# The first feed-forward dealt out in pieces over attention passes and the key/value projection, and the first attention unrolled

## The chip, the core and the metric

The kernel runs on one core of a Trainium2 chip. The metric is device time in microseconds (us), the median of several runs. The core has five engines that run side by side and meet at semaphores: TensorE (PE in the rows, with its weight loads as PEld), VectorE (DVE), ScalarE (ACT), GpSimd (POOL) and SyncE (SP), which issues most DMA transfers. TensorE writes into eight banks of PSUM; the other operands lie in SBUF, here one tensor named arena.

## The reference, cut to what matters

Four batches of 256 tokens of width 256 pass through two layers. Each layer is a gated cross-attention on 2048 context rows (layer 0, shared by all batches) or 512 rows per batch (layer 1), and a gated feed-forward.

```python
x = x + tanh(g_xattn[0]) * L0_xattn(layernorm(x), ctx, ...)   # 16 heads of 16, int8-like q, k, v, probabilities; out @ Wp + bp
x = x + tanh(g_ffn[0])   * L0_ffn(layernorm(x), w1, w3, w2)   # ternary weights, silu(x w1) * (x w3), then w2
x = x + tanh(g_xattn[1]) * L1_xattn(layernorm(x), ctx, ...)   # k, v of layer 1 come from the context alone
x = x + tanh(g_ffn[1])   * L1_ffn(layernorm(x), ...)
```

## The kernel before

The program is written engine by engine. Every engine executes its own list in order, and the list is the order of the Python code; there is no scheduler. The stages follow one another on each engine.

*First attention.* 1024 query rows are eight tiles (NT) of 128; with 16 heads (H0) that makes 128 passes (NU), numbered u. In a pass, TensorE computes the scores of one tile and head against 2048 keys as four matmuls of 512 columns in two halves (`scores`, banks 0 to 3). VectorE reads each half (`least`, L1127), scales it into SBUF and takes the least value; GpSimd adds a constant to it (`exponent_bias`, L288); ScalarE takes the exponential (`exps`, L855); SP transposes the result by DMA (L221); TensorE multiplies it with the values in sixteen small matmuls (`values`, L476, banks 6 and 7). TensorE is three passes ahead with the scores and two behind with the values; a half may be written anew once VectorE has read the one of the pass before. `heads_out` (L1135 to L1140) divides eight heads by their sums and writes them to ON. A hardware loop (`Fori`) runs over seven tiles with sixteen passes in its body; the rest stands outside it.

*Key/value projection of layer 1.* Sixteen tiles (NK): per tile four TensorE matmuls in fp32 of 512 columns (L519, L525) and four transposes (L512); the norm of the keys goes through ScalarE (L878), VectorE (L1195, L1203, L1204), GpSimd (L297) and VectorE again (`k1_norm`, L1173). VectorE also makes w1, w3 and w2 ternary here, in nine steps (`ternary`, L1184, L1186, L1188).

*First feed-forward.* It works on one batch at a time, two tiles of rows: ON is brought into columns (L544), multiplied with Wp (`project`, L562), added to x with a LayerNorm (`projected`: L1236, L1238, L1215, L1217, L1218, GpSimd's root L316, L1224), brought into columns, multiplied with w1 and w3 (`hidden`, L575), halved through a tanh on ScalarE (L895), gated on VectorE (`gated_third`, L1252 and L1253), multiplied with w2 (`contract`, L584) and added to x with the LayerNorm for layer 1 (`contracted`, L1244). The second batch's projection is interleaved with the first one's hidden products, and so on, but nothing of this stage starts before the key/value projection has ended.

*Second layer.* Its queries (L630) start when the last columns of the first feed-forward are there. It is written out without a loop.

Of the kernel before, what the change touches and what calls it, by code (L numbers as in the profile page):

```python
# [5 lines left out]
def build_flamingo(nc, x_d, ctxT_d, mask_d, rows_d, cols_d, Wq0_d, Wkv0_d, Wp0_d, w1T_d, w3T_d, w2T_d,  # L6
# [20 lines left out]
    HB = 6  # L27
# [10 lines left out]
    with ctx:  # L38
# [45 lines left out]
        WgT = view(take(NC * INT // 2), [NC, INT], bf16)  # L84
        WuT = view(take(NC * INT // 2), [NC, INT], bf16)
        WdT = view(take(IB * D // 2), [IB, D], bf16)
# [54 lines left out]
        hT = view(r2, [HB, 2 * P])  # L141
        onT = view(r2 + 1536, [NC, 2 * P])
        xnT = view(r2 + 2048, [NC, 2 * P])
        onS = view(r2 + 3584, [2, D])
        xnA, xnB = view(r2 + 2560, [2, D]), view(r2 + 3072, [2, D])

# [21 lines left out]
        def bank(k, dt=f32):  # L168
# [12 lines left out]
        qt_zero = sem("qt_zero")  # L181
        k0_mm, k0_b, k0_deq, k0_hi, k0_r1, k0_mid, k0_lo = (
# [12 lines left out]
        c_on, c_T, c_Ts, c_y, c_yu, c_var, c_rstd, c_xn = (  # L195
            sem(n) for n in ("c_on", "c_T", "c_Ts", "c_y", "c_yu", "c_var", "c_rstd", "c_xn"))
        c_h, c_e, c_g = sem("c_h"), sem("c_e"), sem("c_g")
# [12 lines left out]
        def _(sp):  # L210
# [21 lines left out]
            sp.wait_ge(c_y, 2 * NB)  # L232
# [11 lines left out]
        def _(po):  # L244
# [40 lines left out]

            def exponent_bias(u, h):
# [3 lines left out]
            with po.Fori(0, NT) as tile:  # L290
                for h in range(H0):
                    exponent_bias(tile * H0 + h, h)


            for t in range(NK):
                po.wait_ge(k1_ms, t + 1)
# [5 lines left out]
            def output(b):  # L302
                if b:

                    po.wait_ge(c_T, 2 * b - 1)
                po.tensor_copy(onS, ON[:, 2 * b:2 * b + 2, :]).then_inc(c_on, 1)

            po.wait_ge(o_used, 2 + 2 * NT)
            output(0)
            for n in range(2 * NB):  # L310
                if n % 2 == 1 or n == 0:
                    b = (n + 1) // 2 + 1 if n else 1
                    if b < NB:
                        output(b)
                po.wait_ge(c_var, n + 1)
                po.tensor_tensor(st[:, 232:234], st[:, 230:232], st[:, 128:130], op=ALU.pow).then_inc(c_rstd, 1)  # L316

# [33 lines left out]
        def _(pe):  # L351
# [101 lines left out]
            def scores(u, h, half):  # L453

# [1068 lines left out]
```

## Time and profile before

| | us |
|---|---|
| median of 3 runs (lowest, highest) | 1169.45 (1168.93, 1170.82) |
| profiled execution, its own time | 1170.74 |
| its span in the trace | 1168.9 |
| first to last read of scores by VectorE (passes) | 119.4 to 479.9 |
| key/value projection on TensorE | 487.5 to 560.3 |
| first feed-forward, up to the first query of layer 1 | 560.3 to 662.0 |

The span runs from the first to the last instruction of the profiled execution. The stretches are cut where the trace shows the first instruction of a stage on the engine named. A time of a stretch in the texts below is in us from the start of the span.

### The profile page before, as it was taken

To read this page: it belongs to the slowest core of one execution; us is meant where nothing else is said; L and a number is where in the kernel's file an instruction comes from. 1 tells how busy PE (TensorE), PEld (TensorE's weight loads), DVE (VectorE), ACT (ScalarE), POOL (GpSimd) and SP (SyncE) were. 2 spreads that over 40 slices of the span, in tenths; PEclk is the share of its full clock that TensorE was granted. 3 is DMA by queue.
4 is the path that set the end of the run, shared out by engine and by line. 5 is a ranking of instruction groups with operands and counts; after the bars stand their busy time and mean duration, and the time that the engine had idled before them with its cause. 6 is when DMAs were issued, how large, how long until landed. Compare 5 with 4: busy or idle time off the path is not lost.

```text
span 1168.9 us, 17599 instructions
## 1 busy us (share of the span) xinstructions
PE 965.7 (83%) x5750; PEld 602.6 (52%) x5794; DVE 904.3 (77%) x1787; ACT 638.8 (55%) x1027; POOL 146.6 (13%) x267
## 2 busy tenths in 40 slices
PE   2776787778777786699689789999999999999765
PEld 1544233333333333344577567777777777777433
DVE  5967899999999999575345267878887887788597
ACT  0568677777777777444111155555555555555533
POOL 5420000000000000022100000101001010110022
PEclk8878556565556557699699899999999999999978
DMA  4400799999999999910000300000000000000000
GB/s 144 158 1 1 131 193 186 181 190 185 181 189 185 181 190 185 224 44 0 1 1 1 108 1 1 1 1 1 1 1 1 1 2 1 1 1 1 1 10 28
DMA packets 277659, 85.05 MB, mean 73 GB/s; under 512 B 266848, under 2 KB 274272, under 8 KB 277344
## 3 DMA queue, kind: packets, MB, share of 16 engines
q1 hardware_dynamic: 273712, 78.40, 34.1%
q10 hardware_dynamic: 3888, 5.91, 1.5%
q8 instruction: 31, 0.51, 0.2%
q14 instruction: 28, 0.23, 0.1%
HBM read 16.14 MB, written 1.05 MB: 15 GB/s over the span
## 4 chain that ended last, share of the span: by engine, by line
PE 47%; issue 37%; DVE 6%; POOL 5%; ACT 3%; DMA 1%; POOLq 1%; ACTq 0%; DVEq 0%; SPq 0%
PE PS L674 10%; PE PS L653 9%; PE PS L663 5%; PE PS L630 5%; PE PS L685 5%; PE PS L575 3%; POOL arena L288 2%; PE PS L584 2%; PE PS L641 2%; PE PS L519 1%; PE PS L525 1%; DMA arena<-in_x 1%; ACT arena L788 1%; PE PS L562 1%; POOL arena L297 1%
## 5 line engine op out<-in xcount | busy, mean ns | idle before, releaser
L1127 DVE TENSOR_SCALAR_CACHE_REDUCE arena<-PS,arena 128x1024 f32<-128x1024 f32 x256 | 334.0, 1313 | 18.5 <-PE PS L456 7.9
L855 ACT ACTIVATE arena<-arena 128x2048 int16<-128x2048 f32 x128 | 256.3, 2002 | 95.9 <-POOL arena L288 95.9
L456 PE MATMUL PS<-arena 128*128 128x512 bf16 x472 | 230.2, 579 | 83.5 <-DVE arena L1127 69.6
L938 ACT ACTIVATE arena<-arena 128x512 f32<-128x512 f32 x128 | 92.4, 722 | 171.4 <-DVE arena L1298 171.4
L653 PE MATMUL PS<-arena 128*128 128x512 f32 x256 | 131.9, 597 | 0.0
L456 PEld LDWEIGHTS PS<-arena 128*128 (+1 forms) x512 | 32.9, 108 | 187.2 <-DVE arena L1127 158.1
L674 PE MATMUL PS<-arena 128*128 128x256 f32 x512 | 127.2, 391 | 1.3 <-ACT arena L948 1.3
L476 PEld LDWEIGHTS PS<-arena 128*128 128x128 f16 x2048 | 82.3, 107 | 69.0 <-issue 57.0
L674 PEld LDWEIGHTS PS<-arena 128*128 128x128 f32 x512 | 92.3, 189 | 31.5 <-ACT arena L948 21.4
L1295 DVE SCALAR_TENSOR_TENSOR arena<-PS,arena 128x512 f32<-128x512 f32 x128 | 95.8, 748 | 1.5 <-POOL arena L323 0.8
L323 POOL TENSOR_TENSOR arena<-arena 128x2 f32<-128x2 f32 x64 | 44.6, 698 | 377.5 <-DVE arena L1282 377.5
L1298 DVE TENSOR_REDUCE arena<-arena 128x1 f32<-128x512 f32 x128 | 87.8, 686 | 4.4
L663 PE MATMUL PS<-arena 128*128 128x128 f32 x512 | 79.2, 277 | 5.4 <-DVE arena L1305 5.3
L476 PE MATMUL PS<-arena 128*128 128x16 bf16 x2048 | 77.4, 175 | 6.6 <-DMA arena<-arena 6.6
L948 ACT ACTIVATE arena<-PS 128x512 f32<-128x512 f32 x128 | 74.4, 581 | 1.6 <-PE PS L663 1.6
L288 POOL TENSOR_TENSOR arena<-arena 128x1 f32<-128x1 f32 x128 | 24.5, 191 | 381.3 <-DVE arena L1127 381.3
L663 PEld LDWEIGHTS PS<-arena 128*128 128x128 f32 x512 | 63.6, 150 | 14.3 <-DVE arena L1305 7.9
L630 PE MATMUL PS<-arena 128*128 128x256 f32 x256 | 67.8, 388 | 0.9 <-ACT arena L890 0.7
L630 PEld LDWEIGHTS PS<-arena 128*128 128x128 f32 x256 | 49.5, 194 | 34.6 <-issue 29.4
L685 PE MATMUL PS<-arena 128*128 128x256 f32 x256 | 66.0, 380 | 0.6 <-ACT arena L957 0.6
L1305 DVE TENSOR_SCALAR arena<-arena 128x512 f32<-128x512 f32 x128 | 62.2, 486 | 4.7 <-DVE arena L1304 0.2
L1304 DVE RECIPROCAL arena<-arena 128x1 f32<-128x1 f32 x128 | 20.9, 163 | 45.5 <-ACT arena L938 45.1
(171 smaller groups left out, 1300.9 us busy)
## 6 DMA issues: line engine op xcount, KB each, us to landing
arena<-in_ctxT SPq DMA_DIRECT2D x4, 512.0 KB, 11.1
arena<-arena SPq DMA_TRANSPOSE x128, 4.5
arena<-in_Wq SPq DMA_DIRECT2D x1, 2048.0 KB, 7.6
arena<-in_Wo SPq DMA_DIRECT2D x1, 2048.0 KB, 13.0
arena<-in_x ACTq DMA_DIRECT2D x1, 1024.0 KB, 10.3
arena<-in_Wg SPq DMA_DIRECT2D x1, 1024.0 KB, 5.8
arena<-in_Wu SPq DMA_DIRECT2D x1, 1024.0 KB, 8.3
arena<-in_Wd SPq DMA_DIRECT2D x1, 1024.0 KB, 10.2
```

The costliest lines, as they stand in the source:

```text
L456: last = nc.tensor.matmul(bank(2 * half + n), QT[:, bass.ds(u, 1), :].rearrange("p a b -> p (a b)"), kT[:, (h % H0) // 2, half * 1024 + n ...
L476: last = nc.tensor.matmul(bank(6 + half)[:, at:at + HD0], PT[h % 4][:, kb, :], v0[:, kb, at:at + HD0], start=(kb == 0), stop=(kb == NK - 1))
L630: last = nc.tensor.matmul(bank(0)[:, 0:2 * P], Wq1[:, c, h * HD1:(h + 1) * HD1], xqT[:, b, c, :], start=(c == 0), stop=(c == NC - 1))
L653: nc.tensor.matmul(bank(1 + a), qT1[:, n % 4, a * P:(a + 1) * P], k1T[:, g, b * SE:(b + 1) * SE], start=True, stop=True).then_inc(l_qk, 1)
L663: last = nc.tensor.transpose(bank(3 + j % 2)[:, k * P:(k + 1) * P], sE[:, j % 2, k * P:(k + 1) * P], idf)
L674: last = nc.tensor.matmul(bank(5)[:, 0:2 * P], v1[:, b * (SE // P) + k, g * HD1:(g + 1) * HD1], sP[n % 2][:, k, :], start=(k == 0), stop=( ...
L685: nc.tensor.matmul(bank(6 + a)[:, 0:D], oT1[:, n % 2, a * P:(a + 1) * P], Wo1[:, h, :], start=(h == 0), stop=(h == H1 - 1)).then_inc(l_wo, 1)
L855: nc.scalar.activation(e16[:, h % 4, :], nS[:, h % 2, :], ACT.Exp, bias=nb1[:, h % 2:h % 2 + 1], scale=-1.0, accum_out=sA[:, bass.ds(u, 1) ...
L938: nc.scalar.activation(sE[:, j % 2, :], sS[:, j % 2, :], ACT.Exp, bias=st[:, 260 + j % 4:261 + j % 4], accum_out=st[:, 264 + j % 4:265 + j ...
L1127: V.tensor_scalar(nS[:, h % 2, half * 1024:(half + 1) * 1024], PS[:, 2 * half:2 * half + 2, :].rearrange("p a b -> p (a b)"), nsq[:, bass. ...
L1295: V.scalar_tensor_tensor(out=sS[:, j % 2, :], in0=bank(1 + j % 2), scalar=st[:, k:k + 1], in1=mask[:, a, :], op0=ALU.mult, op1=ALU.add).th ...
L1298: V.tensor_reduce(st[:, 260 + j % 4:261 + j % 4], sS[:, j % 2, :], AX.X, ALU.max, negate=True).then_inc(l_nb, 1)
```

## The change

The first feed-forward is cut into 36 slots per batch (s = 0 to 35), and each slot is given to a step S of one long sequence: batch b has its slot s in step S = 34 + 32 b + s. Steps 0 to 127 are the attention passes; steps 128 to 159 are the sixteen projection tiles, two steps each; six steps follow. So batch 0 lies over passes 34 to 69, batch 3 begins in the second tile of the projection. The four engines take part in a batch one after another: a slot's piece on TensorE is picked up in the next slot by ScalarE and in the one after by VectorE. The pieces use PSUM banks 4 and 5 in the passes, 6 and 7 afterwards. Gating is now done on 256 columns at a time (six per batch, two operations each) instead of 512 (three per batch). The nine ternary steps move into passes 4, 7, ... 28. GpSimd multiplies the bias of the projection with the gate and adds it to the whole of x before the first pass, so that `projected` has no bias addition any more. The buffers of the feed-forward move into space that later holds weights of layer 1. All loops over the passes are written out.

```diff
+            po.tensor_tensor(bp0, bp0, st[:, 4:5].to_broadcast([P, D]), op=ALU.mult).then_inc(x_gb, 1)
+            po.wait_ge(x_gb, 1)
+            po.tensor_tensor(x, x, bp0.unsqueeze(1).to_broadcast([P, NT, D]), op=ALU.add).then_inc(x_bias, 1)
...
+        def ffn0_bank(S, k):
+            return bank(k + (4 if S < NU else 6))
+
+        def ffn0_slots(S):
+            return [(b, S - 34 - 32 * b) for b in range(NB) if 0 <= S - 34 - 32 * b < 36]
...
+            def ffn0(S):
...
+                    if s == 0:
+                        pe.wait_ge(o_used, 2 + 4 * (b + 1))
...
+                        columns(S, ON[:, 2 * b:2 * b + 2, :], on_T)
+                    elif s in (2, 3):
+                        project(S, b, s - 2)
+                    elif s == 8:
...
+                        columns(S, xn, xn_T)
+                    elif 10 <= s < 22:
+                        hidden(S, b, (s - 10) // 2, (w1T, w3T)[s % 2], s % 2)
+                    elif 24 <= s < 28:
+                        contract(S, b, (s - 24) // 2, 3 * (s % 2))
+                    elif s == 34:
...
+                        columns(S, xn, xq_T)
...
+            for u in range(NU):
+                if u == 40:
+                    pe.wait_ge(tern_done, 3)
+                if u >= 2:
+                    values(u - 2)
+                if u + 3 < NU:
+                    scores(u + 3, 0)
+                ffn0(u)
+                if u + 3 < NU:
+                    scores(u + 3, 1)
...
                 last.then_inc(v1_mm, 1)
+                ffn0(NU + 2 * t)
+                ffn0(NU + 2 * t + 1)
                 if t:
                     k1_transposes(t - 1)
             k1_transposes(NK - 1)
+            for S in range(NU + 2 * NK, LAST_SLOT):
+                ffn0(S)
...
+                    if s == 1:
+                        columns(S, b, onT, on_T, on_Ts)
+                    elif s == 9:
+                        columns(S, b, xnT, xn_T, xn_Ts)
+                    elif 12 <= s < 24 and s % 2 == 0:
+                        half_tanh(S, b, (s - 12) // 2)
+                    elif s == 35:
+                        columns(S, b, xqT[:, b, :, :], xq_T, xq_Ts)
+
+            exps(0)
+            for u in range(NU):
+                if u + 1 < NU:
+                    exps(u + 1)
+                ffn0(u)
...
+                    if s == 4:
+                        residual(S, b, 4, pr_y, pr_used)
+                    elif s == 5:
+                        variances(n1_var)
+                    elif s == 7:
+                        normalized(b, n1_rstd, xq_T, b, n1_xn)
+                    elif 13 <= s < 25 and s % 2:
+                        gated(S, b, (s - 13) // 2)
+                    elif s == 28:
+                        residual(S, b, 5, ct_y, ct_used)
+                    elif s == 29:
+                        variances(n2_var)
+                    elif s == 31:
+                        normalized(b, n2_rstd, xn_T, b + 1, n2_xn)
...
+            for u in range(NU):
+                if u + 2 < NU:
+                    least(u + 2, 0)
+                    least(u + 2, 1)
+                if u == 31:
+                    dve.wait_ge(x_bias, 1)
+                if 4 <= u < 31 and u % 3 == 1:
+                    ternary((u - 4) // 3)
+                if u % H0 == 10:
+                    heads_out(u // H0, 0)
+                if u % H0 == 1 and u > H0:
+                    heads_out(u // H0 - 1, 1)
+                ffn0(u)
```

`residual` is one operation from PSUM over both tiles (L1141 of the changed kernel) and two statistics (L1145); `variances` two aggregations (L1150) and an addition (L1152); `normalized` two operations (L1159); `gated` two operations of 256 columns (L1168, L1169).

What stands on TensorE in the loop of the passes before (L476 the value products, L456 the four score matmuls of a pass; the other rows work out addresses):

```order
L476 MATMUL PS<-arena 128x16 x16
L465 REGISTER_ALU
L456 ISA
L456 MATMUL PS<-arena 128x512 x4
L471 REGISTER_ALU
L476 MATMUL PS<-arena 128x16 x16
```

What stands there now in slots 9 to 11 of a batch (L487 the value products, L474 the scores, L515 two hidden products):

```order
L474 MATMUL PS<-arena 128x512 x4
L487 MATMUL PS<-arena 128x16 x16
L474 MATMUL PS<-arena 128x512 x2
L515 MATMUL PS<-arena 128x256 x2
L474 MATMUL PS<-arena 128x512 x2
L487 MATMUL PS<-arena 128x16 x16
L474 MATMUL PS<-arena 128x512 x2
L515 MATMUL PS<-arena 128x256 x2
L474 MATMUL PS<-arena 128x512 x2
```

Two matmuls of 256 columns stand between the two score pairs, and the address rows are gone. In slots 24 to 27 it is three matmuls of the contraction.

On VectorE, the reads of scores (L1107, two per pass) now have operations of the feed-forward between them; slots 28 to 31 and the `heads_out` (L1115 to L1120) that falls there:

```order
L1107 TENSOR_SCALAR arena<-PS,arena 128x1024 x8
L1141 SCALAR_TENSOR_TENSOR arena<-PS,arena 128x512
L1145 BN_STATS arena<-arena 128x6 x2
L1107 TENSOR_SCALAR arena<-PS,arena 128x1024 x2
L1150 BN_AGGR arena<-arena 128x2 x2
L1152 TENSOR_SCALAR arena<-arena 128x2
L1107 TENSOR_SCALAR arena<-PS,arena 128x1024 x4
L1115 TENSOR_SCALAR arena<-arena 128x8
L1117 RECIPROCAL arena<-arena 128x8
L1120 TENSOR_TENSOR arena<-PS,arena 128x128
L1159 TENSOR_SCALAR arena<-arena 128x256 x2
```

Before, the rows between two reads were only those of `heads_out` and the address rows of the loop; the other seven operations stood behind the projection.

## Rows read from the trace of the kernel before

**Rows 1.** First line of the page.

```profile
span 1168.9 us, 17599 instructions
```

**Rows 2.** Windows: busy of PE, PEld, DVE, ACT, POOL; granted clock, DMA share, GB/s.

```profile
119.40:479.90 360.50, 278.04 (x2471) 112.63 (x2508) 344.23 (x557) 266.06 (x254) 24.32 (x127) 0.59 1.00 183
487.50:560.30 72.80, 67.32 (x200) 30.75 (x197) 44.52 (x74) 27.33 (x48) 16.70 (x17) 0.95 0.17 58
560.30:662.00 101.70, 82.60 (x369) 69.37 (x369) 42.02 (x124) 14.01 (x24) 7.37 (x11) 0.90 0.05 15
```

**Rows 3.** Groups of VectorE in the passes: busy, mean ns, idle before and its releaser.

```profile
L1127 DVE TENSOR_SCALAR_CACHE_REDUCE arena<-PS,arena 128x1024 f32<-128x1024 f32 x256 | 334.0, 1313 | 18.5 <-PE PS L456 7.9 <-issue 0.5
```

**Rows 4.** VectorE in order of time at a turn of the loop: start, duration.

```profile
402.11 1.29 DVE L1127 TENSOR_SCALAR_CACHE_REDUCE arena<-PS,arena 128x1024 f32<-128x1024 f32 x1 [0.48 <-PE PS L456]
```

**Rows 5.** TensorE in order of time: passes at half and full clock, pieces at half clock.

```profile
131.11 0.62 PE L476 MATMUL PS<-arena 128*128 128x16 bf16 x16
131.67 1.03 PE L456 MATMUL PS<-arena 128*128 128x512 bf16 x2
132.96 1.03 PE L456 MATMUL PS<-arena 128*128 128x512 bf16 x2 [0.26 <-DVE arena L1127]
254.37 0.60 PE L456 MATMUL PS<-arena 128*128 128x512 bf16 x2 [0.34 <-DVE arena L1127]
562.16 3.78 PE L562 MATMUL PS<-arena 128*128 128x256 f32 x8 [0.69 <-ACT arena L886]
660.16 1.11 PE L544 MATMUL PS<-arena 128*128 128x128 f32 x4 [4.04 <-DVE arena L1224]
```

**Rows 6.** Groups of VectorE in the feed-forward, and two from other stretches.

```profile
L1244 DVE SCALAR_TENSOR_TENSOR arena<-PS,arena 128x512 f32<-128x512 f32 x2 | 1.5, 750 | 11.1 <-PE PS L584 11.1
L1215 DVE BATCH_NORM_STATS2 arena<-arena 128x6 f32 x8 | 3.4, 425 | 0.3
L1217 DVE BATCH_NORM_AGGREGATE arena<-arena 128x2 f32<-128x6 f32 x16 | 2.8, 177 | 0.7
L1218 DVE TENSOR_SCALAR arena<-arena 128x2 f32<-128x2 f32 x8 | 1.4, 169 | 0.3
L1224 DVE TENSOR_SCALAR arena<-arena 128x256 f32<-128x256 f32 x8 | 3.2, 443 | 3.3 <-POOL arena L316 3.3
L1224 DVE TENSOR_SCALAR arena<-arena 128x256 f32 x8 | 2.9, 410 | 3.4 <-POOL arena L316 3.4
L1078 DVE TENSOR_TENSOR arena<-PS,arena 128x256 f32<-128x256 f32 x6 | 2.5, 424 | 0.2
L1184 DVE TENSOR_SCALAR arena<-arena 128x1536 f32<-128x1536 f32 x3 | 3.0, 1013 | 0.0
```

**Rows 7.** TensorE by single microseconds: busy (instructions), granted clock, DMA share, GB/s.

```profile
487.00:488.00 1.00, 0.89 (x17) 0.50 0.00 0
492.00:493.00 1.00, 1.00 (x3) 0.62 1.00 426
493.00:494.00 1.00, 1.00 (x3) 1.00 1.06 451
573.00:574.00 1.00, 1.00 (x6) 0.50 0.06 16
578.00:579.00 1.00, 1.00 (x6) 0.96 0.00 0
```

**Rows 8.** GpSimd's roots and the first query, in order of time.

```profile
556.27 1.01 POOL L297 TENSOR_TENSOR arena<-arena 128x4 f32<-128x4 f32 x1 [2.87 <-DVE arena L1204]
658.56 0.70 POOL L316 TENSOR_TENSOR arena<-arena 128x2 f32<-128x2 f32 x1 [18.49 <-DVE arena L1218]
661.96 2.07 PE L630 MATMUL PS<-arena 128*128 128x256 f32 x4 [0.69 <-ACT arena L890]
```

More of the change, by code:

```diff
@@ L298, in _ @@
                                  st[:, 128:132], op=ALU.pow).then_inc(k1_rk, 1)
[L302 to L316, printed above, removed]
+            for S in range(NU + 2 * NK, LAST_SLOT):
+                ffn0_norms(S)
             def query_norm(n):
@@ L458, in scores, with values @@
                                             start=True, stop=True)
                 last.then_inc(sc_done, 1)
[L461 to L471 removed]
+            def values(u):
+                tile, h = u // H0, u % H0
+                half, at = h // 8, h * HD0
+                pe.wait_ge(dt_done[u % 4], (u // 4 + 1) * 16)
@@ L483, in step @@
-            def step(tile, h, more=True):
-                u = tile * H0 + h
-                if not isinstance(u, int) or u > 1:
-                    values(tile, u - 2, h - 2)
-                if more:
-                    ahead(u + 3, h + 3)
-            step(0, 0)
-            step(0, 1)
-            with pe.Fori(0, NT - 1) as tile:
-                for h in range(2, H0 + 2):
-                    step(tile, h)
-            for h in range(2, H0):
-                step(NT - 1, h, more=(h + 3 < H0))
@@ new lines, in hidden @@
+            def hidden(S, b, j, w, k):
+                if k == 0:
+                    pe.wait_ge(xn_Ts, b + 1)
+                    if j >= 2:
+                        pe.wait_ge(c_g, HB * b + j - 1)
+                for c in range(NC):
+                    last = nc.tensor.matmul(ffn0_bank(S, 1 - j % 2)[:, k * 2 * P:(k + 1) * 2 * P],
+                                            w[:, c, j * P:(j + 1) * P], xnT[:, c, :], start=(c == 0), stop=(c == NC - 1))
+                if k:
+                    last.then_inc(c_h, 1)
@@ new lines, in gated, with ffn0 @@
+            def gated(S, b, j):
+                h = hT[:, j, :]
+                pair = ffn0_bank(S - 2, 1 - j % 2)
+                dve.wait_ge(c_e, HB * b + j + 1)
+                link(V.scalar_tensor_tensor(out=h, in0=h, scalar=1.0, in1=pair[:, 0:2 * P], op0=ALU.add, op1=ALU.mult))
+                V.tensor_tensor(h, pair[:, 2 * P:4 * P], h, op=ALU.mult).then_inc(c_g, 1)
+            def ffn0(S):
+                for b, s in ffn0_slots(S):
+                    if s == 4:
[12 more added lines that the diff above has]
+                        normalized(b, n2_rstd, xn_T, b + 1, n2_xn)
@@ L1255, in ffn0 @@
-            def ffn0(b, n, first=False, last=False):
-                gated_third(b, 0)
-                if not last:
-                    projected(b + 1, 2 * b + 1, 2 * b + 1, (c_T, n))
-                gated_third(b, 1)
-                gated_third(b, 2)
-                contracted(b, 2 * b + (1 if last else 2), 2 * b + (1 if last else 2), None if first else (c_T, n + (1 if last else 2)))
-            projected(0, 0, 0, None)
-            ffn0(0, 2, first=True)
-            before, steps[0], PER_BATCH = steps[0], 0, 12
@@ L1267, in _ @@
-            with dve.Fori(1, NB - 1) as b:
-                steps[1] = (b - 1) * PER_BATCH + before
-                ffn0(b, 3 * b + 1)
-            assert steps[0] == PER_BATCH, steps[0]
-            steps[0], steps[1] = before + (NB - 2) * PER_BATCH, 0
-            ffn0(NB - 1, 3 * NB - 2, last=True)
+            for S in range(NU + 2 * NK, LAST_SLOT):
+                ffn0(S)
             NH, NU1 = NB * H1, NB * NJ
```

349 lines of the change are left out of this document (140 added, 209 removed).

## The prediction

> **What bounds the kernel now.** The span [rows 1] falls into five stretches. Before 119.4 us lies the preparation, which the change leaves alone but for two GpSimd additions. From the first read of a score half at 119.4 us to the last at 479.9 us lie the 128 passes of the first attention; then 7.6 us for the last transposes to land; then the key/value projection of the second layer from 487.5 to 560.3 us; then the first feed-forward from 560.3 to 662.0 us; then the second layer. I read the busy time of each engine over three of these stretches first [rows 2]. In the passes VectorE is busy 344 of 360.5 us, TensorE 278, and the TensorE clock is 0.59 of full speed. In the projection and in the feed-forward it is the other way round: TensorE is busy 67 of 72.8 us and 83 of 101.7 us, at a clock of 0.95 and 0.90, VectorE 44.5 and 42.
>
> Then the groups of VectorE in the passes: two reads of a score half per pass, 1.313 us each, 334 us in all, with 18.5 us of idle time ahead of them, 7.9 of it on TensorE [rows 3]. One such wait stands at each turn of the loop, 0.48 us [rows 4]. So VectorE sets the pace of the passes, and what is put on it there is paid in full. TensorE has time there, but how much depends on its clock. At half clock one pass costs it two score pairs of 1.03 us and sixteen value products in 0.62 us [rows 5], together 2.68 us. That is as long as VectorE's two reads, 2.63 us. At full clock a score pair takes 0.60 us [rows 5].
>
> So the question of the change is a trade: TensorE work of the feed-forward goes under VectorE's reads, VectorE work of the feed-forward goes on top of them.
>
> **The change, part by part.** *What leaves.* The stretch of 101.7 us as such. Batches 0, 1 and 2 (except the last normalization of batch 2) go into the passes; batch 3 goes into the projection.
>
> *Batch 3 in the projection.* TensorE sets the pace there. A batch is a quarter of the 82.6 us of TensorE work [rows 2], 20.7 us, and it adds in full. The pieces of one tile feed the engines a slot later, so I see no wait that TensorE would come to: a hidden pair is computed in one tile, halved by ScalarE and gated by VectorE in the next, and its bank is wanted in the tile after that. At the end there is a tail. Today GpSimd finishes the last key norm at 557.3 us [rows 8]. Now it must do one more root for batch 3, and from the start of such a root to the first query of the second layer takes 661.96 - 658.56 = 3.40 us [rows 8], which ends at 560.7 us on today's scale. VectorE also has a residual (0.75 + 2 x 0.43) and a variance in the last tile, ahead of the reduction that GpSimd waits for. That is 0 to 2.3 us later, depending on how much of it falls into its idle time. Against 560.3 us the tail costs 0.4 to 2.7 us; I take 2. The two stretches together: 72.8 + 101.7 = 174.5 us become 72.8 + 20.7 + 2 = 95.5 us, **-79.0 us**.
>
> *VectorE work in the passes.* Per batch [rows 6]: two residuals with statistics, 2 x (0.750 + 2 x 0.425) = 3.2 us; two variances, 2 x (2 x 0.177 + 0.169) = 1.05; two normalizations, 4 x 0.38 (6.1 us over sixteen) = 1.5; and twelve gating operations. These are now 256 columns wide instead of 512, and the nearest row of that width and source is 0.424 us, so 5.1. That is 10.9 us, plus 0.04 us ahead of each of 28 operations (0.3 us over eight [rows 6]): 12.0 us a batch. Three batches less one normalization: 35.2 us. The nine ternary steps move from the projection, where they hid behind TensorE, into passes 4 to 28: 9 x 1.01 + 0.4 = 9.4 us. They give nothing back where they were. Together **+44.6 us**.
>
> *The loop.* Unrolling takes away the 0.48 us at each of seven turns: **-3.4 us**. The bias, which cost VectorE an addition per batch, is now added to x by GpSimd before the passes; GpSimd has nothing else to do there, and it is wanted only at pass 31, so nothing.
>
> *ScalarE and the queues.* ScalarE's pieces stand behind an exponential, ahead of the next one, which waits for the next pass anyway. The pieces of a batch are 14.0 / 4 = 3.5 us [rows 2], spread over nine slots, and most of these slots are lengthened on VectorE as well. I cost them at nothing; all of it on the path would be 10.5 us for three batches. GpSimd's two roots a batch (0.70 us [rows 8]) stand between the exponent biases of two passes, each with its input ready one slot before and a pass of time until the next bias is due. SP's load of the last weights still follows the last contraction.
>
> *TensorE work in the passes: the open term.* A piece stands between the two score pairs of a later pass. VectorE wants the second pair after two reads of its own, 2.63 us; TensorE needs 1.03 + piece + 1.03 at half clock, so a single piece in a cold pass holds VectorE up by piece - 0.57 us. At full clock it needs 0.60 + piece + 0.60, and two hidden products take 0.95 (half of the cold half of [rows 5], 3.78 / 2), so it fits. Lower bound: nothing. Upper bound, half clock throughout: a pass with a piece gets longer by the whole piece, since the bare pass already fills TensorE. Pieces of a batch at half clock are 2 x 20.7 = 41.3 us, less the 11.7 us by which VectorE's pieces lengthen the passes anyway: 29.6 us a batch, 89 us for three.
>
> Where between? The clock rises once TensorE works without a gap: from the start at 487.1 us it is full after 5.5 us, from 573.0 us after 5.0 us [rows 7], and in the feed-forward it stayed up on average at 0.90 with TensorE busy 81% of the time [rows 2]. A hidden pass at full clock still has 0.6 + 0.6 + 0.6 + 0.95 = 2.75 us of work in 2.63 + 0.46 us, so few gaps. So I expect each group of pieces to begin cold and to get warm after some 5 us. A batch has three such groups: columns and projection (slots 0 to 3), columns and hidden products (8 to 21), the contraction (24 to 27). The first two enter with one column piece of 1.11 us [rows 5] and one cold pair of 1.89 us, the third with one contraction piece of six records, 2.84 us. That is 1.11 + 1.89 + 1.11 + 1.89 + 2.84 = 8.8 us, less five times 0.57: 6.0 us a batch, **+18 us** for three, nearer to the lower bound.
>
> Against this stands the row of the passes themselves: a clock of 0.59 [rows 2] is (1 - 0.59) / 0.5 = 82% of the time at half. If the clock went on like that through the pieces, 0.82 x 89 = 73 us would be paid in place of 18; that is a rival below. A rule points the same way. The Trainium skill, "TensorE: Matmul & The Clock Gate", section "A second HAM failure mode: psum-queue depth-cycling", says that groups of matmuls with small pauses between them, cycling through PSUM banks, make the clock swing between its levels and lose throughput though each pause is short; the passes of today agree. By that rule the sum would hold the 73, by the rises in rows 7 the 18.
>
> *Sum:* -79.0 + 44.6 - 3.4 + 18 = -19.8 us. Against the profiled execution (1170.74 us, span 1168.9) that is 1150.9 us; the median of the runs is 1.3 us lower, so **1149.6 us**.
>
> **The rivals.**
> *The clock goes up early and stays.* For it: the feed-forward held full speed across its waits. Against it: the passes fall back whenever they are bare, and a third of the slots stays bare. Time: 1149.6 - 18 = 1131.6 us.
> *The clock stays low and TensorE becomes the bound: slower.* Place: the passes with pieces. For it: 0.59 today, with TensorE already level with VectorE. Against it: cold pieces leave TensorE no gap at all, and that is what came before each rise in rows 7. The gain without the clock term is 37.8 us, so it decides where more than 37.8 / 89 = 42% of the cold excess is paid. By the swing of today (73 us) 1204.6 us; with all of it 1220.6 us.
> *ScalarE's pieces delay the exponentials.* The next read of a score buffer waits for the exponential of two passes before. For it: from the end of a read to the end of the exponential there is little less than a pass. Against it: the slots with gating are longer. Time: +10.5 us, 1160 us.
> *The work does not hide at all.* VectorE's share of the moved work never hides; it is in the sum. That TensorE's does not hide either is the upper bound above.
>
> **How the numbers follow.** Forecast (part of the entries cold, 1140 to 1157 us) 0.47; clock up throughout (1131 to 1140) 0.20; ScalarE or another wait in addition (1157 to 1167) 0.13; no difference 0.03; the clock low, slower, 0.17. A difference under 0.2%, some 2.3 us, can't be told from none in this kernel. Range 1131 to 1175 us: it reaches from the lower bound of the clock term to where more than half of its excess is nearly paid, and leaves out most of the slow case. Faster 0.80, same 0.03, slower 0.17.
>
> **What the changed profile would show.** First to last score read in about 420 us (402 without any clock loss, 490 at half clock); waits of VectorE's score reads for TensorE's score line of about 18 us in the passes, gathered at the slots 2, 10 and 24 of each batch; a granted clock that is higher in slots 10 to 27 than in bare ones; gating operations of about 0.42 us; the projection with batch 3 in 93 to 96 us up to the first query. I am wrong if the passes with pieces show half clock throughout with TensorE without a gap, if VectorE waits for ScalarE's exponential, or if TensorE stands still in the passes for nothing that the profile names, which would be unrolled instructions that come late.

## The result and the profile after

| | before | after |
|---|---|---|
| median (lowest, highest), us | 1169.19 (4 runs) | 1121.67 (1120.52, 1122.11; 4 runs) |
| ratio of the times, 95% interval | 1 | 0.9589 [0.9573, 0.9606] |
| span of the profiled execution, us | 1168.9 | 1119.7 |

The kernel is 4.1% faster, 28 us beyond the forecast of 1149.6 and 9 us below the low end of its range. The first line of the page after, answering to [rows 1]:

```profile
span 1119.7 us, 16516 instructions
```

The windows of the profile after, with the columns of [rows 2]: passes, projection with batch 3 up to the first query, and the rest.

```profile
119.80:512.30 392.50, 306.59 (x2773) 160.58 (x2772) 370.62 (x642) 275.00 (x280) 34.09 (x132) 0.76 0.96 169
520.00:610.20 90.20, 85.13 (x294) 49.06 (x291) 44.97 (x95) 31.92 (x58) 17.45 (x18) 0.95 0.24 82
610.20:1119.70 509.50, 471.05 (x2304) 342.34 (x2304) 390.75 (x852) 270.03 (x607) 62.62 (x76) 0.96 0.01 3
```

The passes are 32.0 us longer (392.5 for 360.5), the stretch from the last read to the first query 84.2 us shorter (512.3 to 610.2 for 479.9 to 662.0). The clock in the passes is 0.76 instead of 0.59. Groups of VectorE in the passes, answering to [rows 3] and [rows 6]:

```profile
L1107 DVE TENSOR_SCALAR_CACHE_REDUCE arena<-PS,arena 128x1024 f32<-128x1024 f32 x256 | 330.0, 1311 | 25.5 <-PE PS L474 8.8 <-DVE arena L1107 1.0
L1169 DVE TENSOR_TENSOR arena<-PS,arena 128x256 f32<-128x256 f32 x18 | 7.6, 424 | 0.6
L1168 DVE SCALAR_TENSOR_TENSOR arena<-arena,PS 128x256 f32<-128x256 f32 x18 | 7.5, 415 | 0.0
...
L1141 DVE SCALAR_TENSOR_TENSOR arena<-PS,arena 128x512 f32<-128x512 f32 x5 | 3.7, 746 | 0.0
...
L1131 DVE TENSOR_SCALAR arena<-arena 128x1536 f32<-128x1536 f32 x3 | 3.0, 1015 | 0.0
```

Waits of VectorE's score reads in the passes: in total, times, longest. The longest one for TensorE is the first read of all; the other seven, 3.2 us together, stand behind slots 10, 16 and 24 and at the start of batches 1 and 2. Of each, 0.13 us stands ahead of every second read, with a piece or without; by the lengths of the passes the pieces cost 2.4 us.

```profile
DVE arena L1107 <- PE PS L474: 8.8, 8, 5.6
DVE arena L1107 <- DVE arena L1107: 1.0, 2, 0.5
```

The second row is two waits of 0.48 us, in steps 51 and 120, for which the profile names no other engine. They are as long as the wait at a turn of the loop before [rows 4]; below they turn up without TensorE's pieces too.

So the forecast of 18 us of such waits is what failed most. The groups of TensorE in the passes show where its room is: its score pairs still wait 84.5 us for VectorE although it carries three batches of pieces.

```profile
L474 PE MATMUL PS<-arena 128*128 128x512 bf16 x510 | 205.9, 496 | 85.8 <-DVE arena L1107 84.5
L515 PE MATMUL PS<-arena 128*128 128x256 f32 x144 | 39.2, 397 | 0.0
L523 PE MATMUL PS<-arena 128*128 128x256 f32 x72 | 19.9, 418 | 0.0
```

TensorE in order of time at slot 8 of batch 0 (start, duration; L474 scores, L487 values, L494 columns), answering to the passes of [rows 5]. The columns start at half clock; the score pair right behind them is already short, 0.65 us, and the pass of slot 9, which has no piece, begins with a pair of 0.61.

```profile
253.36 1.04 PE L474 MATMUL PS<-arena 128*128 128x512 bf16 x2 [0.40 <-DVE arena L1107]
254.19 1.06 PE L494 MATMUL PS<-arena 128*128 128x128 f32 x4
255.04 0.65 PE L474 MATMUL PS<-arena 128*128 128x512 bf16 x2
...
256.68 0.61 PE L474 MATMUL PS<-arena 128*128 128x512 bf16 x2 [0.61 <-DVE arena L1107]
```

TensorE alone, by windows: bare passes with ternary steps, then the hidden passes of batches 0, 1 and 2. Busy, granted clock, DMA share, GB/s.

```profile
160.00:190.00 30.00, 22.39 (x192) 0.56 0.95 170
258.02:293.30 35.28, 28.30 (x284) 1.00 0.96 171
357.59:394.95 37.36, 31.89 (x299) 0.91 0.99 170
456.98:494.33 37.35, 31.15 (x299) 0.95 0.96 170
```

The hidden passes of batch 0 run at full clock from end to end. In batches 1 and 2 the clock falls once inside the group, at slot 16, behind the longest of these passes (4.12 us), in which TensorE waits 1.64 us for VectorE:

```profile
476.65 0.71 PE L474 MATMUL PS<-arena 128*128 128x512 bf16 x2 [1.64 <-DVE arena L1107]
477.15 1.91 PE L515 MATMUL PS<-arena 128*128 128x256 f32 x4
478.86 1.06 PE L474 MATMUL PS<-arena 128*128 128x512 bf16 x2
```

This lengthens a pass by 0.36 us in batch 1 and 0.55 in batch 2; batch 0 has the same wait there and keeps its clock. The page of the Trainium skill that the prediction weighed ("TensorE: Matmul & The Clock Gate", section "A second HAM failure mode: psum-queue depth-cycling") tells of a clock that swings between its two levels and costs throughput. The swing is there in the bare passes, at 0.56; in the hidden passes, which have small waits too, little is left of it: batch 1 begins at half clock (slot 10), and there are these two falls.

Projection: TensorE in order of time, three transposes of keys before, then one tile with a hidden piece (L515) after.

```profile
505.87 0.66 PE L512 MATMUL PS<-arena 128*128 128x128 f32 x4
509.80 0.65 PE L512 MATMUL PS<-arena 128*128 128x128 f32 x4
513.96 0.65 PE L512 MATMUL PS<-arena 128*128 128x128 f32 x4
```

```profile
552.59 1.89 PE L515 MATMUL PS<-arena 128*128 128x256 f32 x8
554.31 0.60 PE L579 MATMUL PS<-arena 128*128 128x128 f32 x4
...
558.19 1.89 PE L515 MATMUL PS<-arena 128*128 128x256 f32 x8
```

Before, tiles take 3.93 and 4.16 us in turn: a small wait stands ahead of every other group of transposes. After, a tile with a hidden piece repeats after 558.19 - 552.59 = 5.60 us, and the piece takes 554.31 - 552.59 = 1.72 of it, though its busy time is 1.89. The end of the stretch, answering to [rows 8]:

```profile
605.57 1.01 POOL L329 TENSOR_TENSOR arena<-arena 128x4 f32<-128x4 f32 x1 [5.73 <-DVE arena L1232]
606.54 0.70 POOL L315 TENSOR_TENSOR arena<-arena 128x2 f32<-128x2 f32 x1
607.36 1.12 PE L579 MATMUL PS<-arena 128*128 128x128 f32 x4 [3.78 <-DVE arena L1215]
...
610.22 0.77 PE L621 MATMUL PS<-arena 128*128 128x256 f32 x1 [0.89 <-ACT arena L851]
```

### The profile page after: what moved, and what is told of

It reads as the page before. It is cut to its first block, busy times and chain, and to the rows that moved or that the text cites. A ratio compares the mean times of both kernels' runs of the same rounds, so it can differ in the third digit from the quotient of the medians.

```text
span 1119.7 us, 16516 instructions
## 1 busy us (share of the span) xinstructions
PE 933.8 (83%) x5794; PEld 601.6 (54%) x5794; DVE 896.6 (80%) x1775; ACT 638.5 (57%) x1039; POOL 155.4 (14%) x265
## 4 chain that ended last, share of the span: by engine, by line
PE 51%; DVE 29%; issue 10%; ACT 5%; POOL 3%; DMA 1%; ACTq 0%; DVEq 0%; POOLq 0%; SPq 0%
DVE arena L1107 23%; PE PS L665 11%; PE PS L644 9%; PE PS L654 5%; PE PS L621 5%; PE PS L676 5%; ACT arena L779 3%; PE PS L586 2%; PE PS L474 2%; PE PS L515 2%; PE PS L632 2%; PE PS L592 2%; POOL arena L360 1%; PE PS L523 1%; DMA arena<-in_x 1%
## 5 line engine op out<-in xcount | busy, mean ns | idle before, releaser
L1107 DVE TENSOR_SCALAR_CACHE_REDUCE arena<-PS,arena 128x1024 f32<-128x1024 f32 x256 | 330.0, 1311 | 25.5 <-PE PS L474 8.8
L474 PE MATMUL PS<-arena 128*128 128x512 bf16 x512 | 206.7, 496 | 87.1 <-DVE arena L1107 84.5
L474 PEld LDWEIGHTS PS<-arena 128*128 128x128 bf16 x512 | 34.4, 104 | 170.6 <-DVE arena L1107 164.6
L487 PEld LDWEIGHTS PS<-arena 128*128 128x128 f16 x2048 | 76.8, 102 | 53.7 <-issue 31.3
L305 POOL TENSOR_TENSOR arena<-arena 128x1 f32<-128x1 f32 x128 | 31.0, 242 | 395.1 <-DVE arena L1107 395.1
L487 PE MATMUL PS<-arena 128*128 128x16 bf16 x2048 | 74.2, 173 | 5.8 <-DMA arena<-arena 5.7
L621 PEld LDWEIGHTS PS<-arena 128*128 128x128 f32 x256 | 50.2, 197 | 35.9 <-issue 31.9
```

Of the source, the lines that this page charges most:

```text
L474: last = nc.tensor.matmul(bank(2 * half + n), QT[:, u, :], kT[:, (u % H0) // 2, half * 1024 + n * 512:half * 1024 + (n + 1) * 512], start= ...
L487: last = nc.tensor.matmul(bank(6 + half)[:, at:at + HD0], PT[u % 4][:, kb, :], v0[:, kb, at:at + HD0], start=(kb == 0), stop=(kb == NK - 1))
L621: last = nc.tensor.matmul(bank(0)[:, 0:2 * P], Wq1[:, c, h * HD1:(h + 1) * HD1], xqT[:, b, c, :], start=(c == 0), stop=(c == NC - 1))
L1107: V.tensor_scalar(nS[:, u % 2, half * 1024:(half + 1) * 1024], PS[:, 2 * half:2 * half + 2, :].rearrange("p a b -> p (a b)"), nsq[:, u:u + ...
```

## The experiments

Each ratio is to the kernel before, timed beside the run (1170.2 us; 1170.4 where VectorE's pieces are taken away and where TensorE is kept busy between the groups). Differences to the changed kernel are differences to its 1121.67 us. The times of one kernel spread by up to 6 us, and the first read of scores begins anywhere from 117.3 to 119.8 us even where nothing ahead of it was changed, so the lengths of the passes are the finer measure and are given as well. Where an expectation speaks of theories A and B without more, B is the theory after the result: VectorE is the bound of the passes, what stands on it is paid in full, and TensorE's pieces cost 3 to 4 us. A is the prediction's: 18 us of cold entries, hidden by gains elsewhere.

**The loops alone.** The kernel before, with the loops of the first attention written out on all four engines (the same for `pe`, `act`, `po`):

```diff
-            with dve.Fori(0, NT - 1) as tile:
+            for tile in range(NT - 1):
```

> The kernel before with only the loops of the passes written out on TensorE, VectorE, ScalarE and GpSimd; nothing is moved. Theory A (the prediction's term): only the 0.48 us wait at each of seven turns goes, 3.4 us, about 1165.8 us. Theory B (read from the two traces: bare passes 2.69 instead of 2.70 on average, the passes with heads_out 3.33 instead of 3.51, the turns 3.33 instead of 3.92): 7 to 8 us go, about 1161.5 us. A third possibility, that unrolled instructions come late under the transposes: no gain or slower.

Measured 1161.38 us, ratio 0.9927 [0.9913, 0.994]: -8.8 us, of which the passes hold 6.6 (353.8 for 360.5 us). In the trace the bare passes are 2.68 or 2.69 us, and passes with `heads_out` 3.33, where they were 3.51 before. So a turn of the loop was not its only price: the passes inside its body were longer too. Of the rest, 1.9 us is an earlier first read (117.55 for 119.40 us), for which the edit gives no reason. The Trainium skill, "Runtime: NRT & Kernel Launch", section "Instruction fetch mechanics", says that a taken branch to instructions that are not yet fetched breaks the sequential prefetch, and counts this among the reasons to unroll. The trace agrees on the direction; by that rule the seven turns would gain, and the rows show the passes between them shorter too. Whether the turns waited for instructions is not shown: [rows 4] puts their wait down to TensorE.

**The ternary steps alone, on top of that.** They move from the projection into passes 4 to 28; the feed-forward stays behind the projection.

```diff
+                if 4 <= u < 31 and u % 3 == 1:
+                    ternary((u - 4) // 3)
...
-                if t < 9:
-                    ternary(t)
```

> The loops written out and the nine ternary steps moved from the key/value projection into passes 4 to 28; the feed-forward stays behind the projection. Theory A: 9.4 us slower than the unrolled kernel alone, since the projection gives nothing back. Theory B: the passes get 9.2 us longer, but the projection gets about 2 us shorter, because its tiles (3.87 and 4.16 us in turn before) all take 3.87: about 7 us slower than the unrolled kernel alone.

Measured 1171.99 us, 10.6 more than without; the passes are 9.1 us longer, and the projection is as long as before (70.8 us from its first product to the last transposes), with its tiles alternating as before. The move costs its full price and gives nothing back, as the prediction had it. The 2 us of theory B did not come back: the alternating wait isn't due to the ternary steps.

**TensorE's pieces taken away.** The pieces of batches 0 to 2 in the passes are cut to one column or one transpose each, which leaves out that part of the feed-forward:

```diff
-                for c in range(NC):
+                for c in range(NC if S >= NU else 1):
...
+                if S < NU:
+                    last = nc.tensor.matmul(ffn0_bank(S, 1)[:, a * D:a * D + 1], onT[:, 0, a * P:(a + 1) * P], Wp[:, 0, 0:1], start=True, stop=True)
```

> The changed kernel with TensorE's pieces in the passes cut to one matmul of one column (one transpose for the columns), so that the first feed-forward of batches 0 to 2 is left out of TensorE's work; VectorE, ScalarE and GpSimd do theirs as before. Theory A (pieces cost what cold entries cost, 18 us by the prediction): 1104 us. Theory B (they cost the 3.2 us of waits that the changed profile shows, the clock rising before the heavy ones): about 1118 us, with a granted clock near 0.55 in the passes. Theory C (the pieces pay for themselves by raising the clock): 1122 us or more.

Measured 1118.12 us: all of TensorE's pieces in the passes are worth 3.5 us, 2.4 of them in the passes (390.1 for 392.5 us). Theory A falls. The wait ahead of the first read is the only one left for TensorE:

```profile
DVE arena L1119 <- PE PS L474: 6.4, 1, 6.4
DVE arena L1119 <- DVE arena L1119: 1.0, 2, 0.5
```

The second row is the two waits of 0.48 us again, in the same steps 51 and 120. So TensorE's pieces do not cause them. The kernel with only its loops written out has one of them too, so they seem to come with the unrolled code; what they wait for is not shown. They cost 0.35 us each beyond the usual 0.13.

**VectorE's pieces taken away.** The residuals, statistics, variances, normalizations and gating of batches 0 to 2 are cut to one or two elements, which leaves out that part of the feed-forward.

```diff
+                if b < NB - 1:
+                    V.tensor_scalar(h[:, 0:1], st[:, 506:507], 0.0, None, op0=ALU.add).then_inc(c_g, 1)
+                    return
```

> The changed kernel with VectorE's pieces of batches 0 to 2 (residuals, statistics, variances, normalizations, gating) cut to operations on one or two elements; this leaves out that part of the feed-forward, TensorE's and ScalarE's pieces stay. Theory B (VectorE is the bound, its pieces cost some 27 us in the passes and 2 behind the last read, and TensorE at full clock fits under two bare reads): first to last read about 392.5 - 27 + 1 for the small operations + 2 for cold entries that lose their cover = 368, time 1095 (1092 to 1099). Rival (the slots that VectorE's pieces lengthen are what lets TensorE's pieces fit): waits of VectorE for TensorE of 10 to 20 us in place of 3.2, time 1103 to 1112.

Measured 1094.42 us, ratio 0.9347 [0.9332, 0.9362], as expected: -27 us. The passes take 366.8 us, and VectorE's waits for TensorE are 7.5 us, 4.9 of them the first. So TensorE's pieces fit even under bare passes but for 2.6 us, and VectorE's work is what the passes pay.

```profile
DVE arena L1107 <- PE PS L474: 7.5, 6, 4.9
```

**TensorE's pieces twice.** Columns, projection and hidden products in the passes are issued twice:

```diff
-                for c in range(NC):
+                for c in [c for _ in range(2 if S < NU else 1) for c in range(NC)]:
```

> In the changed kernel, the TensorE pieces of batches 0 to 2 inside the passes are issued twice (columns, projection and hidden products; the contraction once, since it adds up); the result is the same. Theory B (the pieces run at full clock and just fit): a hidden pass has 2.46 us of TensorE work at full clock and 3.08 us of VectorE on average, the doubled one 3.31 us; over slots 10 to 21 that is 39.7 us against 36.9, and 1.3 us for the two projection slots: +4 us a batch, +12 us, about 1134. If the pieces ran at half clock for the most part, the second copies would cost 1.7 us in each of fourteen slots: +72 us, about 1194. If TensorE had much room, or the clock were held up better by the added work: +0 to +3 us.

Measured 1128.2 us, ratio 0.9647 [0.9632, 0.9662]: +6.5 us, about half of what I expected; its four times lie between 1123.9 and 1129.9 us, and the passes are 5.9 us longer (398.4 for 392.5). The reason stands in TensorE's order of time (slots 11 and 12 of batch 0):

```profile
264.72 0.59 PE L474 MATMUL PS<-arena 128*128 128x512 bf16 x2
265.15 1.89 PE L515 MATMUL PS<-arena 128*128 128x256 f32 x8
266.88 0.59 PE L474 MATMUL PS<-arena 128*128 128x512 bf16 x2
267.31 0.55 PE L487 MATMUL PS<-arena 128*128 128x16 bf16 x16
267.71 0.59 PE L474 MATMUL PS<-arena 128*128 128x512 bf16 x2
```

The durations of the first four add up to 3.62 us, but the pass repeats after 267.71 - 264.72 = 2.99. Each group's duration overlaps the next by 0.15 to 0.16 us at full clock. I had added durations here (3.31 us a pass), as the prediction did. So the hidden passes cost 0.8 us a batch more instead of 2.8. Most of the rest, 3.5 us, stands in steps 67, 69, 99 and 101, where the end of one batch meets the start of the next.

**Single pieces in bare passes.** This measures the failed formula itself: the ternary steps stand ahead of the first read, and seven single pieces, with no use for their results, stand between the two score pairs of passes that are otherwise bare.

```diff
+                if u in (4, 13, 17):
+                    for k in range(4):
+                        nc.tensor.transpose(bank(4)[:, k * P:(k + 1) * P], idf, idf)
+                if u in (8, 21, 26, 30):
+                    for k in range(3 if u == 30 else 2):
+                        nc.tensor.matmul(bank(5)[:, 0:2 * P], idf, id2, start=True, stop=True)
```

> In the changed kernel, all nine ternary steps stand ahead of the first read, so that passes 4 to 30 are bare, and seven single pieces of the feed-forward's forms (results unused) are put between the two score pairs of these passes: four transposes in steps 4, 13 and 17, two fp32 products of 256 columns in steps 8, 21 and 26, three such products in step 30. VectorE divides heads by their sums (0.65 us) in steps 10, 17 and 26, so two of the seven are covered by that. The number that counts is by how much the pass after each is longer than 2.69 us. Theory A (the formula of the prediction: a single piece at half clock holds VectorE up by piece - 0.57 us): 0.54 for the transposes of 4 and 13, 0 for 17; 1.32 for 8 and 21, 0.67 for 26; 2.27 for 30; together 6.7 us, and a clock of 0.50 through all of these passes. Theory A' (half clock too, but a piece and a score pair overlap by 0.2 us at each seam, so that 0.97 us of a pass is free): 0 for the transposes, 0.7 for 8 and 21, 0.1 for 26, 1.6 for 30; 3.1 us. Theory B (the clock rises within the first piece, so that the second score pair is already written at full speed): at most 0.3 each, 1 us together, and a score pair of 0.6 instead of 1.03 us right behind the piece.

Measured by the lengths of the passes: 0 for the three transposes, 0.57 us for step 8, 0.96 for step 21, 0 for step 26, 0.48 for step 30; 2.0 us where the formula gives 6.7. (The time, 1117.25 us in two runs, also holds the nine steps that have left the passes.) TensorE in steps 8, 21 and 30 (L569 is the piece, L475 the scores):

```profile
150.49 1.01 PE L475 MATMUL PS<-arena 128*128 128x512 bf16 x2
151.29 1.91 PE L569 MATMUL PS<-arena 128*128 128x256 f32 x4
153.00 0.68 PE L475 MATMUL PS<-arena 128*128 128x512 bf16 x2
...
187.24 1.01 PE L475 MATMUL PS<-arena 128*128 128x512 bf16 x2
188.05 1.91 PE L569 MATMUL PS<-arena 128*128 128x256 f32 x4
189.75 1.06 PE L475 MATMUL PS<-arena 128*128 128x512 bf16 x2
...
212.99 1.01 PE L475 MATMUL PS<-arena 128*128 128x512 bf16 x2
213.80 1.86 PE L569 MATMUL PS<-arena 128*128 128x256 f32 x6
215.50 0.59 PE L475 MATMUL PS<-arena 128*128 128x512 bf16 x2
```

From the start of the first pair to the end of the second, less VectorE's two reads of 2.63 us: 153.68 - 150.49 - 2.63 = 0.56; 190.81 - 187.24 - 2.63 = 0.94; 216.09 - 212.99 - 2.63 = 0.47. That is each measured value within 0.02. So the form of the formula was right. What was wrong is that its terms were durations, which overlap by 0.2 us at each seam at half clock, and that the clock could rise inside the piece, as in step 30 (three products in 1.70 us, as long as two in step 21). None of A, A' and B gives all seven: A' fits steps 8, 21 and 26, B comes nearest at step 30.

**The cover taken away.** Half of the divisions by sums (`heads_out`, 0.65 us on VectorE) happen to stand in slots 8 and 24, in which a group of pieces begins.

```diff
-                if u % H0 == 10:
+                if u % H0 == 14:
```

> In the changed kernel, the division of the first eight heads of a tile (0.65 us of VectorE) stands in the fifteenth pass of a tile instead of the eleventh, so that slots 8 and 24 of a batch, in which a group of TensorE pieces begins cold, lose 0.65 us of VectorE work that stood beside them; slots 12 and 28 get it. Theory cover (the cold entry of a group costs little because this work stands beside it): VectorE waits for TensorE by 0.65 us more in slot 24 or 25 of the three batches, and up to 0.5 in slot 8 or 9: +2 to +3.5 us, about 1124 to 1125. Theory clock (the entry costs little because the clock is up within the first piece): waits unchanged at 3 to 4 us after the first read, time within 1 us of the changed kernel's 1121.7.

Measured 1125.3 us, ratio 0.9612 [0.9596, 0.9628], against 0.9589 for the changed kernel: +2.7 us. The two intervals overlap a little; the trace tells more. The passes are 7.0 us longer, and VectorE's waits behind the first read rise from 3.2 to 11.4 us:

```profile
DVE arena L1107 <- PE PS L474: 16.6, 14, 5.2
```

Slot 24 now holds VectorE up by 1.86 us in each of the three batches (it was 0.91 and 0.52 in two of them), slot 8 by 0.16 (the usual 0.13 and next to nothing) as the transposes fit in any case, slot 2 of batches 1 and 2 by 1.4, which neither theory had, and slot 16 of the same batches by 1.0. At slot 24 the contraction (2.77 us, half clock to its end) shows what an uncovered cold entry costs:

```profile
301.87 1.04 PE L474 MATMUL PS<-arena 128*128 128x512 bf16 x2 [0.54 <-DVE arena L1107]
302.69 2.77 PE L523 MATMUL PS<-arena 128*128 128x256 f32 x6
305.25 1.06 PE L474 MATMUL PS<-arena 128*128 128x512 bf16 x2
```

By the same sum 306.31 - 301.87 - 2.63 = 1.81. So the cover is part of why the entries were cheap. Why only 2.7 of the 7 us reach the median isn't settled: in the profiled executions the passes begin 1.1 us earlier, and the span differs by 4.4.

**Ternary steps into the gap ahead of the first read.** VectorE waits 5.6 us there:

```diff
+            for k in range(5):
+                ternary(k)
...
-                if 4 <= u < 31 and u % 3 == 1:
-                    ternary((u - 4) // 3)
+                if 4 <= u < 16 and u % 3 == 1:
+                    ternary(5 + (u - 4) // 3)
```

> The changed kernel with five of the nine ternary steps placed ahead of the first read of scores, where VectorE waits 5.6 us for TensorE, and the other four in passes 4 to 13. Theory B (VectorE is the bound of the passes and every operation put on it counts in full, while the gap is free): 5 us faster than the changed kernel, about 1116.7 us. Rival (VectorE is not the only bound: TensorE or the exponentials would take the time): under 2 us.

Measured 1115.42 us, ratio 0.954 [0.9524, 0.9555]: -6.3 us, where 5 were expected; the passes are 4.5 us shorter. The gap was free, and the kernel beats both others.

**Normalizations on GpSimd, on top of that.**

```diff
+            def normalized_here(b, rstd_done, free, count, done):
+                po.wait_ge(rstd_done, b + 1)
...
+                    last = po.tensor_scalar(xn[:, a, :], x[:, 2 * b + a, :], st[:, 234 + 2 * a:235 + 2 * a], st[:, 232 + a:233 + a],
+                                            op0=ALU.subtract, op1=ALU.mult)
```

> The version with five ternary steps ahead of the first read (1115.4 us), and in addition the normalizations that fall into the passes (both of batches 0 and 1, the first of batch 2: five, two operations each) on GpSimd, right behind its root, instead of on VectorE. Theory B (VectorE is the only bound of the passes, what stands on it is paid in full): five times 0.65 us less, -3.2 us, 1112.2. Rival (GpSimd's 0.70 us root and two operations of 0.6 us or more make the next exponent bias late, so that VectorE waits for ScalarE's exponential, or the two engines disturb each other over SBUF): no gain or a loss, 1115 to 1120.

Measured 1112.33 us, ratio 0.951 [0.9492, 0.9528]: -3.1 us where 3.2 were expected, though with intervals that overlap a little; the passes are 2.9 us shorter (385.2 for 388.0). An operation takes GpSimd three times VectorE's 0.41 us:

```profile
L312 POOL TENSOR_SCALAR arena<-arena 128x256 f32<-128x256 f32 x10 | 12.1, 1222 | 0.5
```

Root and two operations, 3.1 us, exceed one pass, but none of VectorE's score reads waits for an exponential. This is the fastest version that computes the whole result.

**TensorE kept busy between the groups, on top of that.** In passes without a piece from step 30 on, the second score pair is written twice:

```diff
-                for n in range(2):
+                for n in list(range(2)) * times:
...
+                    scores(u + 3, 1, 1 if u < 30 or ffn0_piece(u) else 2)
```

> The version with four ternary steps in the passes and five normalizations on GpSimd (1112.3 us, 4.8 us of waits of VectorE for TensorE's scores after the first read), and from step 30 on, in every pass without a piece of the feed-forward, TensorE writes the second score pair twice (the same values; VectorE reads once). If the waits come from groups of pieces that begin at half clock, and more work in the passes between them keeps the clock up: a bare pass takes TensorE 1.6 + 0.43 us at full clock, which fits under 2.69, the clock shows 1.00 in the bare passes from step 34 on, and the waits fall under 1.5 us: -3 us, 1109. Rival (the clock falls in the bare passes all the same, and a bare pass then takes TensorE 2.2 + 0.83 us against 2.69): VectorE waits in the bare passes too, 0.3 us in each of some forty, +5 to +12 us.

Measured 1113.66 us, ratio 0.9517 [0.9504, 0.953], the same as without: neither theory. The clock is 1.00 in most bare passes now, and slots 10 and 24 cost nothing any more; but it still falls behind the long passes of slots 4 and 28 (4.25 us, in which TensorE waits for VectorE), and the doubled pair then runs at half clock and holds VectorE up itself:

```profile
314.73 1.06 PE L487 MATMUL PS<-arena 128*128 128x512 bf16 x2
...
317.24 1.78 PE L487 MATMUL PS<-arena 128*128 128x512 bf16 x4 [0.17 <-DVE arena L1123]
```

The waits total 6.4 us behind the first read (4.8 without). So the cold entries can be bought off, at their own price.

## Why the prediction was wrong

| us against before | forecast | measured |
|---|---|---|
| projection with batch 3 for the two stretches | -79.0 | -84.2 |
| VectorE's pieces in the passes | +35.2 | +27.2 |
| ternary steps | +9.4 | +8.9 |
| loop | -3.4 | -6.6 |
| TensorE's pieces (clock) | +18 | +2.4 |
| start and second layer | 0 | +3.0 |
| sum; span | -19.8 | -49.3; -49.2 |

VectorE's pieces and the ternary steps are worked out from the lengths of passes with and without them (a bare one 2.684 us); the loop is what the passes of the run with the loops alone gained, TensorE's pieces what the passes of the run without them gained. The four make 31.9 us, and the windows say 32.0.

**The step that failed** is the open term, "a single piece in a cold pass holds VectorE up by piece - 0.57 us", five times per batch, with the clock up "after some 5 us". It was sized 18 us, and the runs give 2.4 (by the passes) to 3.5 (by the time with the pieces taken away). Three errors add up in it. *First*, durations were added as if nothing overlapped: a bare pass at half clock was put at 2.68 us, while [rows 2] has TensorE busy for 278 / 128 = 2.17 us a pass, at a clock of 0.59. That row lay beside the formula. From starts to starts, by the single pieces, a cold transposing entry costs 0.82 + 0.85 + 1.03 - 2.63 = 0.07 us instead of 0.54, a cold pair of products 0.94 instead of 1.32, the contraction 1.81 instead of 2.27: 2 x 0.07 + 2 x 0.94 + 1.81 = 3.8 us a batch, 11.5 for three. *Second*, the clock did not need the 5 us without a gap of [rows 7]: it rose 1.7 us after TensorE's last wait at slot 8 of batch 0, within the piece in step 30, only behind it in step 21, and at times in bare passes, in which TensorE waits again and again (0.56 between 160 and 190 us). It then stayed up over the next passes. So only nine of the fifteen entries began at half clock: slots 0 and 8 of every batch, slot 10 of batch 1, slot 24 of batches 0 and 1. The six groups of columns among them cost 0.1 us together, the other three 0.2, 0.8 and 0.4 us; the falls at slot 16, which the prediction did not have, cost 0.9. At slot 8 the same piece raised the clock in batch 0 and left it at half in batches 1 and 2, so which entries are cold is in part chance. *Third*, slots 8 and 24 had cover on VectorE that the formula didn't count and that nobody had planned; that was luck. The second and third together take the 11.5 us to 2.4; their shares apart are not settled, since each run that moved one also moved the clock.

**VectorE's pieces** were too dear by 8.0 us: gating in a hidden pass lengthens it by 0.80 us, not 2 x 0.42 + 0.08, by the same overlap, a batch costs 10.0 instead of 12.0, and the second residual and variance of batch 2 (2.0 us) fall behind the last read. That taking them away was worth 27 us confirms the term.

**The projection** gave 5.2 us more. From start to start the pieces between the tiles take 3 x 0.44 + 7 x 1.73 + 2 x 2.59 = 18.6 us (columns, projection and hidden pairs, contraction), not the 20.7 us of busy time. From the first product to the transposes of the last tile but one the projection grew by 16.4 us (83.0 for 66.6), so some 2.2 us of the small waits ahead of the transposes are gone; the piece now stands in front of them, and the norm arrives meanwhile. The ternary run rules out that this came from VectorE's lighter load; that the piece fills the wait is read from the rows and was not tried by itself. The tail is 2.9 us behind the last transposes start, 1.9 before: a cost of 1.0 us where I took 2.

**The loop** was seen only at its turns; the 0.18 us in passes with `heads_out` and the remainder were left out of the sum.

**What was right:** the trade itself, with VectorE's work paid in full and TensorE's nearly hidden; the ternary steps; gating operations of 0.42 us; that ScalarE's and GpSimd's pieces cost nothing (no score read in the passes waits for either). Of the rivals, the clock that is up early was nearest (1131.6), and the clock that stays low, with the skill's rule behind it, did not come about; but no case went below 1131, because the bounds varied only the clock and left the other terms at sums of durations. The second layer lost 2.6 us (509.5 us for 506.9), for a reason that no run shows.

## What to carry to other kernels

Price a TensorE or VectorE piece by the distance from start to start in the trace, not by its duration, and hold the result against the busy time of the stretch per pass: where the two disagree, the sum is wrong. Here the work laid under another engine cost only what its cold entries cost, 2.4 us for some 73 us of TensorE's busy time, so look at what stands beside these entries, and at the clock right behind them. When the bound of a stretch is one engine's stream, what helps is to take operations off that engine or to put them into its waits, as the ternary steps ahead of the first read and the normalizations on GpSimd did: 1112.3 us.

## What was not expected of the hardware

- TensorE's granted clock went from half to full at the end of one piece of 1.06 us at slot 8 of batch 0; the same piece at slot 8 of batches 1 and 2 left it at half, and in step 21 of the single pieces it rose only behind a piece of 1.91 us. Once up it held there through the two bare passes that followed.
- Two groups on TensorE overlap by 0.2 us at half clock and 0.16 at full clock in the rows, two operations of VectorE by 0.04 to 0.08.
- In a hardware loop, passes with three small dependent operations on VectorE were 0.18 us longer each than written out.
